# An audio tower on one core: queues of the first loads, gate transfers, and the order of the steps

## The chip, the core and the metric

The kernel runs on one NeuronCore of a Trainium2 chip. The core has five engines with an instruction stream each: TensorE (PE, matrix products), VectorE (DVE), ScalarE (ACT), GpSimd (POOL) and SyncE (SP). They meet only through semaphores. SP, ACT and POOL also issue DMA transfers, which all run on the core's 16 DMA engines. The metric is the device time of one execution in microseconds, the median of several runs.

## The reference

The input `x` is 8 sequences of 750 positions with 64 features. Three blocks follow one another:

```
out = tanh(tanh(x W_in0 + b) W_in1 + b);  out = |core| * out * out
out = tanh(tanh(out W_out1 + b) W_out0 + b)
h   = conv over time, 15 taps, stride 2          # 8 x 375 x 64
h  += causal linear attention(layernorm(h)) / row count
g   = layernorm(h) gate_w + gate_b;  top 2 of 16 experts, softmax weights
moe = sum over experts of weight * (relu(g_in w1[e] + b1[e]) w2[e] + b2[e])
h  += layernorm(layernorm(h) + moe) * gamma + beta
```

Every expert is computed for every position here; the weight of an expert that was not chosen is zero.

## The kernel before

Batches go in pairs, four groups `g` = 0 to 3; the two batches of a pair lie in partitions 0 to 63 and 64 to 127. A step is named by its stage, its group and its number. T (0 to 8) is the tower of tanh layers and the convolution, A (1 to 12) attention, layer norm and gates, `in` and `out` the two products of one expert, b the product that adds `b2`, F (0 to 6) the last layer norm and the store. S are set-up steps, W matmuls on a constant that only keep TensorE busy, E the "early" experts, see below, H an addition of `beta`. The order of all steps on each engine is written out by hand in the strings of `plan` (lines 294 to 333), and every engine walks through its own string; a step that waits holds up everything behind it on its engine.

**The gates' way.** A.12 on PE (line 1023) turns the gates of a group, so that they lie as 96 rows of 125 positions; ACT copies them out of PSUM (line 519). SP writes them to a table `gates_dram` in memory in three transfers of 32 rows (line 363), waits for them, and loads the table back in nine chunks of one or two experts, each row repeated over 64 partitions, one transfer for each batch of the pair (line 379). DVE multiplies the input of an expert with its loaded gate (`gate`, line 846) and `in` (line 1057) reads the product `xg` from a ring of four. From the second group on, SP waits before each chunk until DVE has used the same chunk of the group before. In the middle of the chunks (`ROWS_AT`) come two transfers of gate rows for `b`.

**Early experts.** Of group 0, experts 0 to 3 (`XE` = 4) do not take that way: DVE scales their input per position (line 834), PE turns it (line 896), ACT copies it into `xg` (line 449). Chunks of those experts are not loaded in group 0.

**First loads.** x comes as one transfer for each batch, 125 partitions with a row of 1,536 bytes each (line 343; for group 0 it is cut into 112 and 13 partitions, one batch on SP and one on ACT; the others are all on SP). The taps of the convolution go through a small table in memory and come back as `band`, 125 shifted copies (line 445), all on ACT's queue: ACT waits in its step S0.3 for the small table before it goes on to the first tanh, T0.1 (line 462).

**w1.** The weights `w1` of 16 experts lie in partitions 0 to 63; DVE subtracts their last row from the others in four pieces (line 701), and SP copies each piece to partitions 64 to 127 (line 392).

Of the kernel before, what the change touches and what calls it, by code (L numbers as in the profile page):

```python
# [9 lines left out]
ALU = mybir.AluOpType  # L10
# [16 lines left out]
PIECE = 4  # L27
BIG = 3.4028234663852886e38
# [14 lines left out]
def audio_tower(nc, x, w_in, b_in, w_out, b_out, core, filt, wq, wk, wv, wo,  # L43
# [14 lines left out]
    with ctx:  # L58
# [127 lines left out]
        def conv_banks(g):  # L186
# [24 lines left out]
        ld_b1 = sem("ld_b1")  # L211
        ld_row = sem("ld_row")
# [60 lines left out]
        gates_out = signal("gates_out", NR, 16)  # L273
        gate_all_ready = [signal(f"gate_all_ready{k}", PAIR, 16) for k in range(len(CHUNKS))]
        gate_rows_in = signal("gate_rows_in", PAIR, 16)
# [32 lines left out]
                in3.11 out3.9 in3.12 out3.10 in3.13 out3.11 in3.14 out3.12 in3.15 out3.13 out3.14 out3.15 F3.1""",
            "scalar": """
                S0.0 S0.3 T0.1 T0.2 T1.0 T0.3 T1.1 T0.4 T1.2 T0.5 T2.0 T3.0 A0.1 T0.6 T1.3 T2.1 A0.2 A0.3 T1.4 T2.2  # L310
                A0.4 T3.1 T1.5 T3.2 T1.6 T2.3 T3.3 A0.8 T2.4 A1.1 T3.4 A0.10 T2.5 T3.5 T2.6 T3.6 A0.12 E0.0 A1.2
                in0.0 E0.1 A1.3 E0.2 in0.1 E0.3 A1.4 in0.2 in0.3 in0.4 in0.5 in0.6 A1.8 in0.7 A2.1 A1.10 in0.8
                in0.9 in0.10 A1.12 in0.11 A2.2 in0.12 A2.3 in0.13 A2.4 in0.14 in0.15 in1.0 in1.1 A2.8 F0.2 in1.2
                in1.3 A2.10 A3.1 in1.4 in1.5 in1.6 A2.12 in1.7 A3.2 in1.8 A3.3 in1.9 A3.4 in1.10 in1.11 in1.12
                in1.13 in1.14 in1.15 in2.0 in2.1 A3.8 F1.2 in2.2 in2.3 in2.4 A3.10 in2.5 in2.6 in2.7 A3.12 in2.8
                in2.9 in2.10 in2.11 in2.12 in2.13 in2.14 in2.15 in3.0 in3.1 F2.2 in3.2 in3.3 in3.4 in3.5 in3.6
                in3.7 in3.8 in3.9 in3.10 in3.11 in3.12 in3.13 in3.14 in3.15 F3.2 F3.5""",
            "vector": """
                T0.0 S0.6 S0.4 S0.1 S0.8 T0.2 S0.2 S0.5 S0.14 T0.6 A0.2 T0.8 T1.4 A0.3 S0.10 S0.11 S0.12 S0.13 A0.5
                T1.6 A0.7 T1.8 T2.4 H0.0 T3.4 A0.9 A0.10 A0.11 E0.0 T2.6 E0.1 A1.2 E0.2 T2.8 E0.3 A1.3 T3.6 gate0.4  # L320
                T3.8 gate0.5 gate0.6 A1.5 gate0.7 gate0.8 A1.7 gate0.9 gate0.10 H1.0 gate0.11 A1.9 A1.10 gate0.12
                A1.11 gate0.13 gate0.14 gate0.15 A2.2 A2.3 gate1.0 gate1.1 gate1.2 A2.5 gate1.3 F0.0 A2.7 gate1.4
                F0.2 gate1.5 H2.0 F0.3 A2.9 gate1.6 A2.10 gate1.7 A2.11 gate1.8 F0.4 gate1.9 F0.6 gate1.10 gate1.11
                A3.2 gate1.12 gate1.13 A3.3 gate1.14 gate1.15 A3.5 gate2.0 gate2.1 A3.7 gate2.2 gate2.3 H3.0
                gate2.4 F1.0 gate2.5 F1.2 F1.4 F1.3 gate2.6 gate2.7 A3.9 gate2.8 A3.10 gate2.9 A3.11 gate2.10 F1.6
                gate2.11 gate2.12 gate2.13 gate2.14 gate2.15 gate3.0 gate3.1 gate3.2 gate3.3 gate3.4 F2.0 gate3.5
                F2.2 F2.4 F2.3 gate3.6 gate3.7 gate3.8 F2.6 gate3.9 gate3.10 gate3.11 gate3.12 gate3.13 gate3.14
                gate3.15 F3.0 F3.2 F3.4 F3.3 F3.6""",
            "gpsimd": """
                T0.7 A0.6 T1.7 T2.7 T3.7 A1.6 A2.6 F0.3 A3.6 F1.3 F2.3 F3.3""",  # L330
            "sync": """
                S0.10 S0.11 S0.12 S0.13 A0.12 A1.12 F0.5 A2.12 F1.5 A3.12 F2.5 F3.5""",
# [23 lines left out]
        def _(sp):  # L356
            def stage_a(g, s):
                if s == 12:

                    sp.wait_ge(gates_t_ready.sem, gates_t_ready.after(g, 1))  # L360
                    rows = gates_dram[g].rearrange("b e (r p) -> r b e p", r=NR)
                    for r in range(NR):
                        sp.dma_start(rows[r], gates_t[r * PAIR * E:(r + 1) * PAIR * E, :]).then_inc(gates_out.sem, 16)
                    sp.wait_ge(gates_out.sem, gates_out.after(g, NR))
                    for k, (e0, e1) in enumerate(zip(CHUNKS, CHUNKS[1:] + [E])):
                        if k == ROWS_AT:
                            if g == 0:
# [31 lines left out]
            for b in range(PAIR):  # L399
                load_x(sp, 1, b)  # L400
# [18 lines left out]
        def _(act):  # L419
# [72 lines left out]
            def stage_a(g, s):  # L492
# [615 lines left out]
```

## Time and profile before

| | us |
|---|---|
| three runs | 174.49, 172.58, 172.31 |
| median | 172.58 |
| the profiled execution | 172.13 |
| its span, first to last instruction | 170.1 |
| PE busy in it | 150.2 (88%) |
| DVE busy | 103.6 (61%) |
| ACT busy | 89.3 (52%) |
| DMA, mean over the span | 100 GB/s |

The profile is of one execution. A busy PE is not PE at its peak, since matmuls are pipelined. "DMA share" is the mean busy share of the 16 DMA engines: 0.50 is eight engines' worth. A wait for several semaphores is put down to the one that came last.

### The profile page before, as it was taken

What the parts mean: (1) busy time and instruction counts of PE and PEld (TensorE: products, weight loads), DVE (VectorE), ACT (ScalarE), POOL (GpSimd) and SP (SyncE); (2) the same over time, 40 slices, a digit from 0 to 9 for tenths busy, and PEclk for the clock granted to TensorE, in tenths of its full rate; (3) what the DMA queues carried; (4) which work ended last, traced back from release to release, by engine and by line L of the source; (5) the groups of instructions that cost most, each with busy time, mean ns of one, the idle gap of its engine ahead of it and who ended that gap; (6) DMA issues with size and microseconds to landing.
All of it is one profiled execution on the core that took longest, in us unless ns stands there. A gap on an engine that the chain in (4) does not pass through costs nothing.

```text
span 170.1 us, 4076 instructions
## 1 busy us (share of the span) xinstructions
PE 150.2 (88%) x1532; PEld 83.6 (49%) x1532; DVE 103.6 (61%) x413; ACT 89.3 (52%) x145; POOL 29.2 (17%) x49
## 2 busy tenths in 40 slices
PE   6939899978899999999699999999999969999700
PEld 5825766747754545355354445455544533555300
DVE  0604129598997898535999745868962467540251
ACT  0347686784666455563336554654566536556210
POOL 8990003033033030000330000303000003000030
PEclk9999999999999999999999999999999999999975
DMA  3326366500017930057960237970022798200002
GB/s 106 101 74 181 115 162 103 123 9 0 0 30 194 259 92 0 11 136 191 252 163 0 58 81 211 242 209 0 4 58 73 208 248 215 45 0 4 0 0 45
DMA packets 15112, 17.02 MB, mean 100 GB/s; under 512 B 8174, under 2 KB 11287, under 8 KB 15029
## 3 DMA queue, kind: packets, MB, share of 16 engines
q1 hardware_dynamic: 13789, 16.15, 36.7%
q10 hardware_dynamic: 856, 0.46, 0.9%
q0 software_dynamic: 448, 0.15, 0.7%
q8 instruction: 12, 0.20, 0.5%
q14 instruction: 7, 0.06, 0.1%
HBM read 15.27 MB, written 0.97 MB: 95 GB/s over the span
## 4 chain that ended last, share of the span: by engine, by line
PE 44%; DMA 17%; issue 15%; DVE 8%; SPq 6%; ACT 3%; ACTq 2%; POOL 2%; POOLq 1%; DVEq 0%
PE z L1057 12%; PE y L1071 11%; DMA gate_all<-gates_dram 7%; DMA band<-filt_pad 5%; SPq L379 5%; DMA filt_pad<-filt_row 3%; PE a L987 2%; PE z L945 2%; PE a L973 2%; DMA gates_dram<-gates_t 2%; PE a L1018 2%; PE z L957 2%; PE a L997 2%; PE z L1033 2%; DVE h L755 1%
## 5 line engine op out<-in xcount | busy, mean ns | idle before, releaser
L532 ACT ACTIVATE hid<-z 128x750 f32<-128x750 f32 x64 | 50.5, 796 | 39.0 <-PE z L1057 34.8
L1057 PE MATMUL z<-xg,w_s 64*64 64x375 f32 x512 | 58.3, 481 | 0.3 <-ACT hid L532 0.3
L1071 PE MATMUL y<-hid,w_s 64*64 64x375 f32 x512 | 56.7, 479 | 0.0
L846 DVE TENSOR_TENSOR xg<-xa_t,gate_all 128x375 f32<-128x375 f32 x60 | 32.3, 547 | 25.0 <-PE z L1057 13.7
L1057 PEld LDWEIGHTS z<-xg,w_s 64*64 64x64 f32 x512 | 21.0, 132 | 19.6 <-issue 15.1
L1071 PEld LDWEIGHTS y<-hid,w_s 64*64 64x64 f32 x512 | 21.3, 132 | 18.6 <-issue 15.3
L587 POOL TENSOR_TENSOR stat_A<-stat_A,minus_half 125x6 f32<-125x6 f32 x4 | 6.2, 1561 | 53.6 <-DVE stat_A L760 53.6
L587 POOL TENSOR_TENSOR stat_F<-stat_F,minus_half 125x6 f32<-125x6 f32 x4 | 5.3, 1320 | 56.0 <-DVE stat_F L647 56.0
L593 POOL TENSOR_TENSOR stat_t<-stat_t,minus_half 125x6 f32<-125x6 f32 x4 | 5.9, 1486 | 25.3 <-DVE stat_t L727 25.3
L799 DVE TENSOR_REDUCE y_t<-y 128x375 f32<-128x750 f32 x4 | 3.7, 934 | 6.4 <-PE y L1071 6.4
L1033 PE MATMUL z<-centring,y_t 128*125 128x128 f32 x24 | 3.6, 285 | 4.2 <-DVE y_t L799 4.1
L987 PE MATMUL a<-q_t,ut 64*125 64x375 f32 (+2 forms) x48 | 7.2, 405 | 0.0
L749 DVE SCALAR_TENSOR_TENSOR attn<-a,causal_cap 125x125 f32<-125x125 f32 (+1 forms) x16 | 5.2, 350 | 3.0 <-PE a L987 2.8
L504 ACT ACTIVATE attn<-a 125x250 f32<-125x250 f32 (+1 forms) x16 | 5.1, 328 | 3.4 <-PE a L987 2.3
L755 DVE SCALAR_TENSOR_TENSOR h<-a,stat_t,hres 125x64 f32<-125x64 f32 x24 | 5.0, 277 | 2.0 <-PE a L1003 2.0
L859 PE MATMUL a<-ident 128*128 128x128 f32 x22 | 4.8, 383 | 1.6 <-POOL ident L547 1.6
L637 DVE BATCH_NORM_STATS2 halves_T<-hres 125x6 f32<-125x64 f32 x24 | 3.4, 210 | 4.5 <-ACT hres L489 4.5
L1033 PEld LDWEIGHTS z<-centring,y_t 128*125 128x125 f32 x24 | 2.9, 187 | 6.2 <-issue 4.1
L997 PE MATMUL a<-attn,xv 125*64 125x375 f32 (+2 forms) x48 | 6.0, 382 | 0.0
L818 DVE SCALAR_TENSOR_TENSOR y_out<-scaled,stat_F,h 125x64 f32<-125x64 f32 x24 | 5.0, 279 | 1.4 <-POOL stat_F L587 1.4
L987 PEld LDWEIGHTS a<-q_t,ut 64*125 64x125 f32 x48 | 3.9, 183 | 3.5 <-issue 2.7
L434 ACT ACTIVATE csq_F<-cent_F 125x384 f32<-125x384 f32 x4 | 2.1, 523 | 6.6 <-DVE cent_F L803 6.5
(174 smaller groups left out, 196.2 us busy)
## 6 DMA issues: line engine op xcount, KB each, us to landing
gate_all<-gates_dram SPq DMA_DIRECT2D x54, 187.5 KB, 3.9
x_in<-in_x_dram SPq DMA_DIRECT2D x6, 187.5 KB
gate_all<-gates_dram SPq DMA_DIRECT2D x12, 93.8 KB, 2.8
out_dram<-y_out SPq DMA_DIRECT2D x7, 93.8 KB
w_s<-in_L_ffn_w_dram SPq DMA_DIRECT2D x1, 512.0 KB, 8.8
w_s<-w_s SPq DMA_DIRECT2D x4, 128.0 KB, 2.7
w_s<-in_L_ffn_w_dram SPq DMA_DIRECT2D x1, 504.0 KB
w_last<-last_row SPq DMA_DIRECT2D x1, 504.0 KB
```

Source lines behind the costliest of these rows:

```text
L379: sp.dma_start(gate_all[b * D:(b + 1) * D, e0:e1, :], gates_dram[g, b, e0:e1].partition_broadcast(D))\
L532: act.activation(hid[:, n % HID], z_pair[e % 2][:, :, 0:TO], ACT.Relu).then_inc(hid_ready.sem, 1)
L587: nc.gpsimd.tensor_tensor(stat[k][:, 2, :], stat[k][:, 1, :], minus_half[:], ALU.pow).then_inc(ln_rstd[k].sem, 1)
L593: nc.gpsimd.tensor_tensor(stat_t[g][:, 2, :], stat_t[g][:, 0, :], minus_half[:], ALU.pow).then_inc(ln_rstd["T"].sem, 1)
L749: nc.vector.scalar_tensor_tensor(out=dst, in0=src, scalar=0.0, in1=cap, op0=ALU.max, op1=ALU.min).then_inc(diag_ready.sem, 1)
L755: ins = nc.vector.scalar_tensor_tensor(out=h2[g][:, j, :], in0=a1[0:TOK, j * D:(j + 1) * D], scalar=stat_t[g][:, 2, j:j + 1], in1=hres[g][ ...
L846: nc.vector.tensor_tensor(xg[:, n % XG], xa_t[g % 2][:], gate_all[:, e], ALU.mult).then_inc(xg_ready.sem, 1)
L987: ins = mm((a0, a1)[b][0:TOK, at:at + (NR - m) * TOK], ut[g][f, m * TOK:(m + 1) * TOK], q_t[f, m * TOK:TO], start=True, stop=True)
L997: ins = mm(a0[b * D:(b + 1) * D, m * TOK:TO], xv1[g][:, PAIR * m + b, :], attn[:, b, at[m]:at[m] + (NR - m) * TOK], start=m == 0, stop=m = ...
L1033: ins = mm(z[0][0][0:TOK, r * P:(r + 1) * P], y_t[:, r * TOK:(r + 1) * TOK], centring[:], start=True, stop=True)
L1057: ins = mm(z[e % 2][b][q, 0:TO], w1_s[f, e, q], xg[f, n % XG], start=True, stop=True)
L1071: ins = mm(y[h][b * D:(b + 1) * D, 0:TO], w2_s[q, e, :], hid[q, (E * g + e) % HID, b], start=e == 0, stop=e == E - 1)
```

## The change

- The taps' small table and `band` move from ACT's queue to SP's, ahead of `w_out` and of x of the groups 2 and 3; one batch of x of the groups 1 to 3 moves from SP to ACT.
- The gates of a group are written to memory in one transfer instead of three, each chunk is loaded by one transfer for both batches instead of two, whose source has three levels: 2 batches, 64 repeats, a row; the gate rows come in one transfer, two chunks later (`ROWS_AT` 4 to 6), and wait for b of the group before, not of the one before that.
- `XE` goes from 4 to 0: all inputs of group 0 take the way through memory. Steps E leave the plan.
- `w1` of experts 0 to 7 lies in the lower and of 8 to 15 in the upper partitions; two subtractions over 127 partitions replace four over 63, and four copies bring each half to the other side.
- `b2` and the gate rows lie in 64 partitions; both products of b add into the first bank of `y`.
- The plan's strings are written anew. On PE, T2.0 comes before T0.5, and T3.4, A1.2, T2.5, A1.3, T3.5, T2.6 and A1.4 lie between A0.12 and in0.0. On DVE, gate0.0 to gate0.3 come after T1.8 and A1.3, F2.6 between gate3.14 and gate3.15. On SP, A2.12 comes before the store F0.5.

```diff
-ROWS_AT = 4
-XE = 4
+ROWS_AT = 6
+XE = 0
+HALF = 8
...
-        gates_out = signal("gates_out", NR, 16)
-        gate_all_ready = [signal(f"gate_all_ready{k}", PAIR, 16) for k in range(len(CHUNKS))]
-        gate_rows_in = signal("gate_rows_in", PAIR, 16)
+        gates_out = signal("gates_out", 1, 16)
+        gate_all_ready = [signal(f"gate_all_ready{k}", 1, 16) for k in range(len(CHUNKS))]
+        gate_rows_in = signal("gate_rows_in", 1, 16)
...
             "tensor": """
+                T0.0 S0.8 W0.3 T0.1 S0.1 W0.2 S0.2 T0.2 S0.7 T0.3 T1.0 T0.4 T2.0 T0.5 T1.1 T0.6 A0.1 T2.1 A0.2 T1.2
+                T2.2 A0.3 T3.0 A0.4 T1.3 A0.5 T3.1 T2.3 T1.4 T3.2 T2.4 A0.8 A0.9 T1.5 T3.3 T1.6 A1.1 A0.12 T3.4
+                A1.2 T2.5 A1.3 T3.5 T2.6 A1.4 in0.0 T3.6 A1.5 in0.1 in0.2 out0.0 in0.3 out0.1 out0.2 out0.3 in0.4
...
             "vector": """
+                T0.0 S0.4 S0.1 S0.6 S0.2 S0.8 T0.2 S0.5 T0.6 A0.2 T0.8 S0.14 A0.3 S0.10 A0.5 T1.4 A0.7 T2.4 S0.11
+                A0.9 A0.10 A0.11 T1.6 T3.4 A1.2 H0.0 T1.8 A1.3 gate0.0 gate0.1 gate0.2 gate0.3 A1.5 gate0.4 gate0.5
...
+                gate3.5 F1.6 gate3.6 gate3.7 gate3.8 gate3.9 gate3.10 F2.3 gate3.11 gate3.12 gate3.13 F2.4 gate3.14
+                F2.6 gate3.15 F3.0 H3.0 F3.2 F3.3 F3.4 F3.6""",
...
             "sync": """
-                S0.10 S0.11 S0.12 S0.13 A0.12 A1.12 F0.5 A2.12 F1.5 A3.12 F2.5 F3.5""",
+                S0.10 S0.11 S0.12 S0.13 A0.12 A1.12 A2.12 F0.5 A3.12 F1.5 F2.5 F3.5""",
...
-                    rows = gates_dram[g].rearrange("b e (r p) -> r b e p", r=NR)
-                    for r in range(NR):
-                        sp.dma_start(rows[r], gates_t[r * PAIR * E:(r + 1) * PAIR * E, :]).then_inc(gates_out.sem, 16)
-                    sp.wait_ge(gates_out.sem, gates_out.after(g, NR))
+                    sp.dma_start(bass.AP(gates_dram, g * PAIR * E * TO, [[TOK, NR], [TO, PAIR * E], [1, TOK]]),
+                                 gates_t[:]).then_inc(gates_out.sem, 16)
+                    sp.wait_ge(gates_out.sem, gates_out.after(g, 1))
...
-                            if g >= 2:
-                                sp.wait_ge(b2_added.sem, b2_added.after(g - 2, 1))
-                            for b in range(PAIR):
-                                sp.dma_start(gate_rows[b * D:b * D + E, g % 2, :], gates_dram[g, b])\
-                                    .then_inc(gate_rows_in.sem, 16)
+                            if g:
+                                sp.wait_ge(b2_added.sem, b2_added.after(g - 1, 1))
+                            sp.dma_start(gate_rows[0:PAIR * E, g % 2, :], gates_dram[g].rearrange("b e t -> (b e) t"))\
+                                .then_inc(gate_rows_in.sem, 16)
...
-                        for b in range(PAIR):
-                            sp.dma_start(gate_all[b * D:(b + 1) * D, e0:e1, :],
-                                         gates_dram[g, b, e0:e1].partition_broadcast(D))\
-                                .then_inc(gate_all_ready[k].sem, 16)
+                        src = bass.AP(gates_dram, (g * PAIR * E + e0) * TO, [[E * TO, PAIR], [0, D], [1, (e1 - e0) * TO]])
+                        sp.dma_start(gate_all[:, e0:e1, :].rearrange("p e t -> p (e t)"), src)\
+                            .then_inc(gate_all_ready[k].sem, 16)
...
             load_x(sp, 0, 0, (0, SPLIT, TOK))
+            sp.dma_start(filt_pad[0:1, MID:MID + TAPS], filt.unsqueeze(0)).then_inc(ld_filt, 16)
...
+            load_x(sp, 1, 0)
+            sp.wait_ge(ld_filt, 48)
+            shifts = bass.AP(filt_pad, 0, [[1, TOK], [1, BANDW]])
+            sp.dma_start(band[:, 0:BANDW], shifts).then_inc(ld_band, 16)
             for b in range(PAIR):
                 sp.dma_start(w_tok[b * D:(b + 1) * D, 2:4, b * D:(b + 1) * D],
                              w_out.rearrange("n d m -> d n m")).then_inc(ld_out, 16)
             for g in (2, 3):
-                for b in range(PAIR):
-                    load_x(sp, g, b)
+                load_x(sp, g, 0)
...
-                    nc.vector.tensor_tensor(w1_s[0:DX, es], w1_s[0:DX, es], w1_last[:, es], ALU.subtract).then_inc(w1_ready, 1)
+                    nc.vector.tensor_tensor(w1_s[0:P - 1, es], w1_s[0:P - 1, es], w1_last[0:P - 1, es], ALU.subtract).then_inc(w1_ready, 1)
...
                 elif s == 4:
                     dve.wait_ge(ln_cent["F"].sem, ln_cent["F"].after(g, 1))
+                    if g:
+                        dve.wait_ge(y_out_ready.sem, y_out_ready.after(g - 1, PAIR))
...
-                    ins = mm(y[b][f, 0:TO], b2_s[f, :], gate_rows[f, g % 2], start=False, stop=False)
+                    ins = mm(y[0][b * D:(b + 1) * D, 0:TO], b2_s[:, b, :], gate_rows[:, g % 2], start=False, stop=False)
```

## Rows read from the trace of the kernel before

**Rows 1.** The page: PE's line, then PE, DMA share and GB/s in 40 slices.

```profile
PE 150.2 (88%) x1532; PEld 83.6 (49%) x1532; DVE 103.6 (61%) x413; ACT 89.3 (52%) x145; POOL 29.2 (17%) x49
PE   6939899978899999999699999999999969999700
DMA  3326366500017930057960237970022798200002
GB/s 106 101 74 181 115 162 103 123 9 0 0 30 194 259 92 0 11 136 191 252 163 0 58 81 211 242 209 0 4 58 73 208 248 215 45 0 4 0 0 45
```

**Rows 2.** PE's timeline, two `in` steps one expert apart: start us, us.

```profile
128.09 0.81 PE L1057 MATMUL z<-xg,w_s 64*64 64x375 f32 x8
129.35 0.81 PE L1057 MATMUL z<-xg,w_s 64*64 64x375 f32 x8
```

**Rows 3.** Waits of the whole run: us in total, times, longest us.

```profile
DVE xg L846 <- DMA gate_all<-gates_dram: 10.9, 9, 2.3
ACT buf_b L462 <- DMA filt_pad<-filt_row: 4.7, 1, 4.7
PE z L1033 <- DVE y_t L799: 4.1, 3, 1.5
PE y L927 <- ACT buf_b L462: 2.6, 1, 2.6
```

**Rows 4.** DMA issues by line: count, KB each, median us from issue to landing.

```profile
gate_all<-gates_dram SPq DMA_DIRECT2D x54, 187.5 KB, 3.9
x_in<-in_x_dram SPq DMA_DIRECT2D x6, 187.5 KB
gate_all<-gates_dram SPq DMA_DIRECT2D x12, 93.8 KB, 2.8
out_dram<-y_out SPq DMA_DIRECT2D x7, 93.8 KB
gates_dram<-gates_t SPq DMA_DIRECT2D x12, 15.6 KB, 1.7
```

**Rows 5.** Windows: stretch; us; PE, PEld, DVE, ACT, POOL busy; PEclk; DMA share; GB/s.

```profile
17.00:18.00 1.00, 1.00 (x10) 1.00 (x11) 0.00 (x0) 0.17 (x1) 0.00 (x0) 1.00 0.33 121
57.00:58.00 1.00, 1.00 (x20) 0.51 (x16) 0.97 (x7) 0.54 (x2) 0.00 (x0) 1.00 0.93 255
166.50:169.50 3.00, 0.00 (x0) 0.00 (x0) 0.03 (x1) 0.00 (x0) 0.00 (x0) 0.50 0.30 64
```

**Rows 6.** SP's timeline: group 0's first gate transfers and the chunks of group 3.

```profile
46.93 1.25 SPq L363 DMA_DIRECT2D gates_dram<-gates_t  x3
49.27 1.12 SPq L379 DMA_DIRECT2D gate_all<-gates_dram  x2
...
128.42 5.35 SPq L379 DMA_DIRECT2D gate_all<-gates_dram  x8
133.81 1.04 SPq L372 DMA_DIRECT2D gate_rows<-gates_dram  x2
134.90 6.20 SPq L379 DMA_DIRECT2D gate_all<-gates_dram  x10
```

**Rows 7.** The end on DVE, from the last sum over `y` to the output.

```profile
159.84 0.94 DVE L799 TENSOR_REDUCE y_t<-y 128x375 f32<-128x750 f32 x1 [6.38 <-PE y L1071]
165.27 1.26 DVE L818 SCALAR_TENSOR_TENSOR y_out<-scaled,stat_F,h 125x64 f32<-125x64 f32 x6 [1.43 <-POOL stat_F L587]
```

**Rows 8.** PE's lines: the turns of the early experts, all 12 of them.

```profile
L896 PE MATMUL y<-ident,xe 125*128 125x125 f32 x12 | 2.1, 286 | 0.6 <-ACT hres L489 0.6
```

**Rows 9.** PE's timeline: T0.5, T2.0 (reads x of group 2), T3.4, T2.5, T3.5, A0.12.

```profile
19.69 1.55 PE L957 MATMUL a<-conv_w,buf_b 125*128 125x122 f32 x12 [0.45 <-DVE conv_w L684]
21.08 0.81 PE L911 MATMUL z<-ident,x_in 125*128 125x125 f32 x6
...
38.54 1.47 PE L945 MATMUL y<-w_tok,buf_a 128*125 128x128 f32 x12
...
42.20 1.53 PE L957 MATMUL z<-conv_w,buf_b 125*128 125x122 f32 x12
43.57 1.50 PE L957 MATMUL y<-conv_w,buf_b 125*128 125x122 f32 x12
...
46.07 0.27 PE L1023 MATMUL a<-ident,gates 125*96 125x125 f32 x1
```

**Rows 10.** DVE's timeline: the four pieces of `w1`, and one product with a gate.

```profile
28.89 2.49 DVE L701 TENSOR_TENSOR w_s<-w_s,w_last 63x512 f32<-63x512 f32 x4
...
128.97 0.55 DVE L846 TENSOR_TENSOR xg<-xa_t,gate_all 128x375 f32<-128x375 f32 x1 [0.64 <-PE z L1057]
```

More of the change, by code:

```diff
@@ L211, in audio_tower @@
         ld_b1 = sem("ld_b1")
+        last_blank = sem("last_blank")
         ld_row = sem("ld_row")
@@ L318, in audio_tower @@
-            "vector": """
[L319 to L328, printed above, removed]
+                T0.0 S0.8 W0.3 T0.1 S0.1 W0.2 S0.2 T0.2 S0.7 T0.3 T1.0 T0.4 T2.0 T0.5 T1.1 T0.6 A0.1 T2.1 A0.2 T1.2
@@ new lines, in audio_tower @@
+                out3.2 in3.5 out3.3 in3.6 out3.4 in3.7 out3.5 in3.8 out3.6 in3.9 out3.7 in3.10 out3.8 in3.11 b3.0
+                in3.12 out3.9 out3.10 in3.13 out3.11 in3.14 out3.12 in3.15 out3.13 out3.14 out3.15 F3.1""",
+            "scalar": """
+                S0.0 T0.1 T0.2 T0.3 T1.0 T0.4 T2.0 T0.5 T1.1 T0.6 A0.1 T2.1 A0.2 T1.2 A0.3 T2.2 A0.4 T3.0 T1.3 T3.1
+                T2.3 T1.4 A0.8 T3.2 T1.5 A0.10 T3.3 T1.6 A0.12 A1.1 T2.4 A1.2 T3.4 T2.5 A1.3 T3.5 T2.6 A1.4 T3.6
+                in0.0 in0.1 in0.2 in0.3 in0.4 A1.8 in0.5 in0.6 A2.1 A1.10 in0.7 in0.8 A1.12 A2.2 in0.9 in0.10 A2.3
+                A2.4 in0.11 in0.12 in0.13 in0.14 in0.15 in1.0 A2.8 in1.1 in1.2 A2.10 in1.3 F0.2 in1.4 in1.5 A3.1
+                A2.12 in1.6 A3.2 in1.7 in1.8 A3.3 in1.9 in1.10 A3.4 in1.11 in1.12 in1.13 in1.14 in1.15 in2.0 A3.8
+                in2.1 F1.2 in2.2 in2.3 in2.4 in2.5 A3.10 in2.6 in2.7 in2.8 A3.12 in2.9 in2.10 in2.11 in2.12 in2.13
+                in2.14 in2.15 in3.0 in3.1 in3.2 in3.3 in3.4 in3.5 in3.6 F2.2 in3.7 in3.8 in3.9 in3.10 in3.11 in3.12
+                in3.13 in3.14 in3.15 F3.2 F3.5""",
@@ L389, in setup @@
             def setup(_, s):
-                sp.wait_ge(w1_ready, s - 9)
-                es = slice(PIECE * (s - 10), PIECE * (s - 9))
-                sp.dma_start(w1_s[D:P, es], w1_s[0:D, es]).then_inc(ld_copy[s - 10], 16)
+                k = s - 10
+                sp.wait_ge(w1_ready, k % 2 + 1)
+                here, there = (slice(0, D), slice(D, P)) if k < 2 else (slice(D, P), slice(0, D))
+                lo = PIECE * (k % 2)
+                sp.dma_start(w1_s[there, HALF + lo:HALF + lo + PIECE], w1_s[here, lo:lo + PIECE]).then_inc(ld_copy[k], 16)
             load_x(sp, 0, 0, (0, SPLIT, TOK))
+            sp.dma_start(filt_pad[0:1, MID:MID + TAPS], filt.unsqueeze(0)).then_inc(ld_filt, 16)
+            sp.wait_ge(filt_zero, 1)
+            sp.dma_start(filt_pad[0:1, 0:MID], filt_row[:, 0:MID]).then_inc(ld_filt, 16)
+            sp.dma_start(filt_pad[0:1, MID + TAPS:ROW], filt_row[:, 0:ROW - MID - TAPS]).then_inc(ld_filt, 16)
             sp.wait_ge(zeroed, 1)
@@ L404, in _ @@
             for g in (2, 3):
-                for b in range(PAIR):
-                    load_x(sp, g, b)
+                load_x(sp, g, 0)
             sp.dma_start(last_row[:], w1[:, DX, :]).then_inc(ld_row, 16)
-            sp.dma_start(w1_s[DX:D].rearrange("h e f -> h (e f)"), b1.rearrange("e f -> (e f)").unsqueeze(0)).then_inc(ld_b1, 16)
-            sp.dma_start(w1_s[0:DX], w1[:, 0:DX, :].rearrange("e h f -> h e f")).then_inc(ld_w1, 16)
+            for b in range(PAIR):
+                es, at, one = slice(b * HALF, (b + 1) * HALF), slice(b * D, b * D + DX), slice(b * D + DX, (b + 1) * D)
+                sp.dma_start(w1_s[one, 0:HALF].rearrange("h e f -> h (e f)"),
+                             b1[es].rearrange("e f -> (e f)").unsqueeze(0)).then_inc(ld_b1, 16)
+                sp.dma_start(w1_s[at, 0:HALF], w1[es, 0:DX, :].rearrange("e h f -> h e f")).then_inc(ld_w1, 16)
             sp.wait_ge(ld_row, 16)
-            sp.dma_start(w1_last[:].rearrange("h e f -> h (e f)"),
-                         last_row[:].rearrange("e f -> (e f)").partition_broadcast(DX)).then_inc(ld_w1, 16)
+            sp.wait_ge(last_blank, 1)
+            for b in range(PAIR):
+                sp.dma_start(w1_last[b * D:b * D + DX].rearrange("h e f -> h (e f)"),
+                             last_row[b * HALF:(b + 1) * HALF].rearrange("e f -> (e f)").partition_broadcast(DX)).then_inc(ld_w1, 16)
             sp.dma_start(w2_s[:], w2.rearrange("e f h -> f e h")).then_inc(ld_w2, 16)
@@ L424, in _ @@
             act.dma_start(bias_row[:], b_out[0].unsqueeze(0).unsqueeze(0).broadcast_to([1, NR * PAIR, D])).then_inc(ld_row_b, 16)
+            load_x(act, 1, 1)
             act.wait_ge(warm, 1)
             act.activation(scratch[:, 1:2], scratch[:, 0:1], ACT.Tanh).then_inc(warm, 1)
-            act.dma_start(filt_pad[0:1, MID:MID + TAPS], filt.unsqueeze(0)).then_inc(ld_filt, 16)
-            act.wait_ge(filt_zero, 1)
-            act.dma_start(filt_pad[0:1, 0:MID], filt_row[:, 0:MID]).then_inc(ld_filt, 16)
-            act.dma_start(filt_pad[0:1, MID + TAPS:ROW], filt_row[:, 0:ROW - MID - TAPS]).then_inc(ld_filt, 16)
+            for g in (2, 3):
+                load_x(act, g, 1)
             def square(k, g):
@@ L517, in stage_a @@
                     if g:
-                        act.wait_ge(gates_out.sem, gates_out.after(g - 1, NR))
+                        act.wait_ge(gates_out.sem, gates_out.after(g - 1, 1))
                     act.copy(gates_t[:], a1[0:NJ * E, 0:TOK]).then_inc(gates_t_ready.sem, 1)
@@ L840, in gate @@
                     k = CHUNKS.index(e)
-                    dve.wait_ge(gate_all_ready[k].sem, gate_all_ready[k].after(g - (e < XE), PAIR))
+                    dve.wait_ge(gate_all_ready[k].sem, gate_all_ready[k].after(g - (e < XE), 1))
                 if n == XE or g and e == 0:
@@ L1056, in expert_in @@
                         q = slice(h * D, (h + 1) * D)
-                        ins = mm(z[e % 2][b][q, 0:TO], w1_s[f, e, q], xg[f, n % XG], start=True, stop=True)
+                        ins = mm(z[e % 2][b][q, 0:TO], w1_s[f, (e + HALF * b) % E, q], xg[f, n % XG], start=True, stop=True)
                 ins.then_inc(z_done.sem, 1)
@@ L1063, in expert_out @@
                     pe.wait_ge(ld_w2, 16)
-                    pe.wait_ge(xe_ready, XE)
+                    pe.wait_ge(hres_ready.sem, hres_ready.after(NG - 1, 1))
                     pe.wait_ge(ld_b2, 16 * PAIR)
```

63 lines of the change are left out of this document (24 added, 39 removed).

## The prediction, on record before the change was run

> **What bounds the kernel now.** I read the page first. PE is busy for 150.2 of 170.1 us, and its slices are full from about 47 us to 160 us, the experts' stretch [rows 1]: outside it there is little to gain. Next PE's timeline: the `in` steps of neighbouring experts start 1.26 us apart, one `in` and one `out` of 0.63 us each, back to back [rows 2]. Then the waits, for what PE still loses: 4.1 us in three waits on the sum before F.1, and 2.6 us before T0.2, where ACT itself had stood for 4.7 us on the taps' small table [rows 3]. DVE waits 10.9 us for loaded gates, yet no `in` of PE waits for DVE: that wait is covered.
>
> The cover is the point to look at. An expert needs 128 partitions x 375 gates x 4 bytes = 192 KB every 1.26 us, 152 GB/s on end. A chunk of two experts is two transfers of 187.5 KB [rows 4], and in group 3 nine such pairs are issued between 128.4 and 141.1 us [rows 6]. While they run, 0.93 of the 16 DMA engines are busy and move 255 GB/s [rows 5]. So the way of the gates has less than a factor of two in hand.
>
> **How many engines a transfer gets.** The windows show that not all transfers use all engines. The loads of x (125 partitions) hold the busy share at 0.33 with 121 GB/s, and the two last stores (125 partitions as well) hold it at 0.30: 5 of 16 is 0.31. The gate loads (64 partitions) reach 0.93 [rows 5]. 125 divides evenly among 5, and 64 among 16. I read this as: a transfer is dealt out along the outermost level of its access patterns, to the largest number of engines that divides it. Both old gate patterns have 64 outermost. The new source pattern has 2 outermost (the batches), then 64 repeats, then the row. Dealt out along 2, the transfer runs on two engines. No row here shows a large transfer with a short outermost level, so this is a reading, not a measurement; the price of it is so large that it decides the forecast.
>
> The Trainium skill states this rule in its page "DMA: Bandwidth & Descriptors" (section "Why a DMA increments its semaphore by 16 and not by 1"): the largest number up to 16 that divides the slowest level of both patterns. The share of 0.33 at 125 partitions agrees; for the new pattern the rule gives 2, too.
>
> **The gate loads, worked out for two engines.** Per busy engine the x loads move 121 / (16 x 0.33) = 22.9 GB/s in pieces of 1,536 bytes, the stores 64 / (16 x 0.30) = 13.3 GB/s in pieces of 256 bytes [rows 5]: 67.0 and 19.2 ns a piece, so 0.0373 ns per byte and 9.6 ns fixed. A gate piece of 3,000 bytes (two experts) then takes 122 ns, one of 1,500 bytes 66 ns. A group has two chunks of one expert and seven of two, 64 pieces each per engine: 64 x (2 x 66 + 7 x 122) ns = 63 us, four groups 252 us. Bounds: without the fixed part 229 us; at the gate loads' own rate now, 255 / (16 x 0.93) = 17.1 GB/s, where 15 busy engines share the memory, 359 us. I take 252, since few busy engines are what the x rows show.
>
> At this rate two experts take 7.8 us to load and 2.5 us to compute, so PE, ACT and DVE wait for nearly every chunk, and the experts' stretch is a row of loads. The sum, in us of the span:
>
> - First chunk issued at 44. It is at 49.27 now, 3.2 after A0.12 [rows 6, 9]. In the new order T3.4, T2.5 and T3.5 (4.5 us of PE) lie behind A0.12 instead of before it, and ACT's wait goes; against that T2.0, which needs x of group 2, now stands ahead of T0.5. Bounds 38 and 47.
> - 1.7 for start and landing, the time that a small gate write takes [rows 4]; then 252 of loads.
> - Three times between groups 4.1: the write of the next gates is on three engines at most (outermost level 3), two of which are the loaded ones, and lands only when they have drained (1.7), then SP issues (5.35 / 8 = 0.67 [rows 6]) and the first chunk starts (1.7). Together 12.2.
> - 3.0 for the store of group 0, which is issued ahead of group 3's chunks: 2 x 93.8 KB at 64 GB/s [rows 4, 5].
> - The end, 18.1: gate3.14 0.55 [rows 10]; F2.6 behind it waits until the store of group 1 has landed, and that lies behind the last chunks on the same engines (3.0 + 1.7, less 0.5 of cover); its own 1.26 [rows 7]; gate3.15 0.55; the last expert 1.3; then 170.1 - 159.84 = 10.3 from the last sum to the end [rows 7].
>
> 44 + 1.7 + 252 + 12.2 + 3 + 18.1 = 331 of span. The profiled execution was 172.13 with a span of 170.1, so 2.0 more: **333 us**; its own time stands 0.3% below the median of 172.58.
>
> **The other edits**, which hide behind that or are small.
> - E leaves: 12 turns, 2.1 us of PE [rows 8]; DVE's four scalings become four products of 0.55 [rows 10]. It makes group 0's first four experts wait for memory. Covered now by E itself; afterwards by T3.4 to A1.4, some 8 us.
> - Taps and `band` to SP: frees 2.6 us of PE [rows 3]. Queued behind SP's new wait for the small table are `w_out` and x of groups 2 and 3, so T0.3 and T2.0 may come later. Between -2.6 and +2.
> - `w1`: two subtractions instead of four, 1.25 of 2.49 us less on DVE [rows 10], beside PE's work: 0. The copies keep their bytes and number.
> - One write instead of three and one issue a chunk instead of two: some 6 us a group less of SP's issuing [rows 6], which only matters where SP is the limit: 0.
> - b: two products as before, 0. F.3 ahead of F.4 at the end: the scaling moves under POOL's power, about -0.1.
> - A second `in`, or A2.8, before F0.1 and F2.1: up to -2.7 of the 4.1 us [rows 3].
>
> **Rivals.**
> 1. *The transfer is dealt out over all engines*, by the 128 partitions that it writes. For it: a destination of 128 divides by 16, and bytes and piece sizes stay as they are. Against it: the loads of x, whose both sides have 125, can't tell which side counts. Then -2.6, -2.1 and -2 of the edits above remain, 0.5 back for T2.0: 166. It decides at the number of engines: 152 GB/s at 24.6 GB/s each is 6.2, so from seven engines on PE never waits. Chance 0.14. The same page of the Trainium skill speaks for the edit itself ("Rules for kernel authors"): two transfers to disjoint halves of the partitions only serialize, so one of 128 partitions should be used. No run here shows such a pair replaced; by that rule alone the time would be this rival's.
> 2. *All engines, but the head gains nothing*: x of groups 1 to 3 shares five engines, still busy at 17 us [rows 5], and T2.0 holds T0.5 at 19.7 or later [rows 9]. Left are E and F.1 against a round trip through memory that shows: 170, chance 0.04.
> 3. *Something between*, such as four engines: 126 us of loads, some 205 in all. Chance 0.02.
>
> The forecast has 0.80.
>
> **How the numbers follow.** The range covers the forecast's own bounds: 229 us of loads, a start at 38 and a shorter end give about 290; loads at 19 GB/s per engine give 400. It leaves out rivals 1 to 3 (0.20). Two per cent, 3.5 us, is about what a measurement can tell here, the three runs being 1.3% apart. Faster: rival 1, 0.14; within 2%: rival 2, 0.04; slower: the forecast and rival 3, 0.82.
>
> **What would show it.** Right: in the experts' stretch the DMA share stays near 0.13 (2 of 16) at about 50 GB/s; DVE's largest wait is for `gate_all`, some 200 us; a 375 KB transfer lands more than 7 us after the one before. The step on the start: A0.12 before 42 us. The step on the end: F2.6 waiting for a store. Wrong: a DMA share above 0.5 with single transfers of 375 KB, and PE full from 46 us on; then the edits of the head decide.

## The result, and the profile after

The changed kernel takes 329.89 us (median of 10 runs, 328.74 to 330.35), the kernel before in the same series 173.63 (172.31 to 175.81): a ratio of 1.901, 95% interval 1.895 to 1.906. The forecast was 333, 290 to 400. The profiled execution took 329.47 with a span of 327.7, and its times are used below.

First the page's slices after, beside [rows 1] of before: PE and DMA in tenths, the granted clock, GB/s.

```profile
PE   7999996573794956573858374576356655563770
PEclk9999998759567795779698777767977557758776
DMA  3461021111111111111110111111111111111111
GB/s 92 137 173 35 18 55 37 51 52 56 51 55 52 40 39 51 50 58 51 53 54 36 43 51 50 56 51 61 49 54 33 51 51 56 53 53 58 58 26 23
```

PE, full from 47 to 160 us before, now has gaps in nearly every slice, and the DMA row is a string of ones: from the seventh slice on the transfers use between one and two tenths of the engines and never stop. PE works in bursts, at a mean granted clock of 0.79 (0.98 before). A window says it exactly (us; busy us and count of PE, PEld, DVE, ACT, POOL; clock, DMA share, GB/s): PE is busy for 61% of it. [rows 5] had a share of 0.93 at 255 GB/s for the loads of the same bytes:

```profile
60.00:260.00 200.00, 121.85 (x896) 51.68 (x897) 60.28 (x252) 45.04 (x72) 10.49 (x7) 0.76 0.14 50
```

0.14 of 16 engines is 2.2, at 50 GB/s. The waits (total, number, longest) show who pays, against the 10.9 us that DVE waited for gates before [rows 3], when PE had no wait for `xg`:

```profile
DVE xg L855 <- DMA gate_all<-gates_dram: 178.5, 34, 8.1
PE z L1063 <- DVE xg L855: 90.7, 32, 5.8
```

DVE's products now follow the landings one by one. From its timeline (start, duration, instruction, idle time before it and what ended it; `issue` stands where the profile shows nothing that was waited for): the first two chunks of group 0, then the last chunk of a group and the first of the next, three times, and the end of the kernel with the last sum over `y`:

```profile
55.55 0.55 DVE L855 TENSOR_TENSOR xg<-xa_t,gate_all 128x375 f32<-128x375 f32 x1 [5.07 <-DMA gate_all<-gates_dram]
59.60 0.55 DVE L855 TENSOR_TENSOR xg<-xa_t,gate_all 128x375 f32<-128x375 f32 x1 [3.50 <-DMA gate_all<-gates_dram]
...
112.70 1.01 DVE L855 TENSOR_TENSOR xg<-xa_t,gate_all 128x375 f32<-128x375 f32 x2 [5.94 <-DMA gate_all<-gates_dram]
120.77 0.55 DVE L855 TENSOR_TENSOR xg<-xa_t,gate_all 128x375 f32<-128x375 f32 x1 [7.06 <-DMA gate_all<-gates_dram]
...
177.74 1.01 DVE L855 TENSOR_TENSOR xg<-xa_t,gate_all 128x375 f32<-128x375 f32 x2 [5.87 <-DMA gate_all<-gates_dram]
185.94 0.55 DVE L855 TENSOR_TENSOR xg<-xa_t,gate_all 128x375 f32<-128x375 f32 x1 [3.47 <-issue]
...
243.45 0.55 DVE L855 TENSOR_TENSOR xg<-xa_t,gate_all 128x375 f32<-128x375 f32 x1 [5.96 <-DMA gate_all<-gates_dram]
253.21 0.55 DVE L855 TENSOR_TENSOR xg<-xa_t,gate_all 128x375 f32<-128x375 f32 x1 [8.10 <-DMA gate_all<-gates_dram]
...
310.33 0.55 DVE L855 TENSOR_TENSOR xg<-xa_t,gate_all 128x375 f32<-128x375 f32 x1 [6.13 <-issue]
312.36 1.26 DVE L827 SCALAR_TENSOR_TENSOR y_out<-scaled,stat_F,h 125x64 f32<-125x64 f32 x6 [1.48 <-DMA out_dram<-y_out]
...
317.19 0.94 DVE L806 TENSOR_REDUCE y_t<-y 128x375 f32<-128x750 f32 x1 [3.11 <-PE y L1077]
```

A chunk of one expert takes 59.60 - 55.55 = 4.05 us, one of two (112.70 - 59.60) / 7 = 7.59. Two experts cost PE 2.5 us [rows 2], so the loads set the pace.

### The profile page after: what moved, and what is told of

The parts are those of the page before. It is cut to its first block, busy times and chain, and to the rows that moved or that the text cites. A ratio compares the mean times of both kernels' runs of the same rounds, so it can differ in the third digit from the quotient of the medians.

```text
span 327.7 us, 4004 instructions
## 1 busy us (share of the span) xinstructions
PE 208.9 (64%) x1518; PEld 102.2 (31%) x1518; DVE 100.4 (31%) x411; ACT 87.1 (27%) x141; POOL 30.5 (9%) x50
## 3 DMA queue, kind: packets, MB, share of 16 engines
q1 hardware_dynamic: 12802, 16.48, 15.1%
## 4 chain that ended last, share of the span: by engine, by line
DMA 60%; SPq 17%; issue 9%; PE 6%; DVE 5%; ACT 1%; POOL 1%; POOLq 0%; DVEq 0%; ACTq 0%
DMA gate_all<-gates_dram 44%; DMA gates_dram<-gates_t 14%; SPq L379 8%; SPq L350 5%; DMA w_tok<-in_L_tok_W_out_dram 3%; SPq L372 2%; PE z L1063 1%; DVE xg L855 1%; PE y L1077 1%; PE z L920 1%; PE a L954 1%; PE z L945 1%; POOLq L59 0%; POOL stat_A L594 0%; POOL stat_F L594 0%
## 5 line engine op out<-in xcount | busy, mean ns | idle before, releaser
L1063 PE MATMUL z<-xg,w_s 64*64 64x375 f32 x512 | 78.8, 698 | 100.7 <-DVE xg L855 90.7
L855 DVE TENSOR_TENSOR xg<-xa_t,gate_all 128x375 f32<-128x375 f32 x64 | 33.7, 547 | 188.1 <-DMA gate_all<-gates_dram 178.5
L1077 PE MATMUL y<-hid,w_s 64*64 64x375 f32 x512 | 69.5, 626 | 0.0
L1063 PEld LDWEIGHTS z<-xg,w_s 64*64 64x64 f32 x512 | 22.9, 181 | 142.2 <-issue 136.0
L1077 PEld LDWEIGHTS y<-hid,w_s 64*64 64x64 f32 x512 | 27.4, 176 | 30.9 <-issue 27.7
L1006 PE MATMUL a<-attn,xv 125*64 125x375 f32 (+2 forms) x48 | 7.2, 443 | 0.7 <-ACT attn L510 0.7
L1042 PE MATMUL z<-centring,y_t 128*125 128x128 f32 x24 | 5.0, 363 | 1.2 <-DVE y_t L806 1.2
L1006 PEld LDWEIGHTS a<-attn,xv 125*64 125x64 f32 x48 | 3.7, 157 | 5.2 <-issue 2.4
L1042 PEld LDWEIGHTS z<-centring,y_t 128*125 128x125 f32 x24 | 4.2, 255 | 3.5 <-issue 3.5
L868 PEld LDWEIGHTS a<-ident 128*128 128x128 f32 x20 | 4.5, 326 | 1.7 <-POOL ident L553 1.6
```

What stands on the lines that cost most here:

```text
L855: nc.vector.tensor_tensor(xg[:, n % XG], xa_t[g % 2][:], gate_all[:, e], ALU.mult).then_inc(xg_ready.sem, 1)
L868: mm(a0[:, 0:P], ident[:], ident[:], start=True, stop=True)
L1006: ins = mm(a0[b * D:(b + 1) * D, m * TOK:TO], xv1[g][:, PAIR * m + b, :], attn[:, b, at[m]:at[m] + (NR - m) * TOK], start=m == 0, stop=m = ...
L1042: ins = mm(z[0][0][0:TOK, r * P:(r + 1) * P], y_t[:, r * TOK:(r + 1) * TOK], centring[:], start=True, stop=True)
L1063: ins = mm(z[e % 2][b][q, 0:TO], w1_s[f, (e + HALF * b) % E, q], xg[f, n % XG], start=True, stop=True)
L1077: ins = mm(y[h][b * D:(b + 1) * D, 0:TO], w2_s[q, e, :], hid[q, (E * g + e) % HID, b], start=e == 0, stop=e == E - 1)
```

## The experiments

My theory: the source of the new load has 2 as its outermost level, so the transfer runs on two engines. Rival A: the new step orders, or the write of the gates, hold the loads back. Rival B: one transfer into 128 partitions is slow as such, because of its destination or because all pieces read one row. All further kernels with two loads a chunk have the changed kernel as their base. Kernels 2, 3, 4 and 11 were executed once each; 3, 4 and 11 bring other gates to part of the partitions, so only their times and rows count. A ratio is to the kernel before in the same series.

**1. Two loads a chunk put back**, all else of the change kept:

```diff
-src = bass.AP(gates_dram, ..., [[E * TO, PAIR], [0, D], [1, (e1 - e0) * TO]])
-sp.dma_start(gate_all[:, e0:e1, :].rearrange("p e t -> p (e t)"), src)
+for b in range(PAIR):
+    sp.dma_start(gate_all[b * D:(b + 1) * D, e0:e1, :],
+                 gates_dram[g, b, e0:e1].partition_broadcast(D))
```

> The changed kernel with its gate loads alone put back to two transfers a chunk, 64 partitions each. Theory (the outermost level of the source, 2, puts the single transfer on two engines): all of the loss goes; DMA share in the experts' stretch above 0.8, DVE's wait for gate_all under 20 us, and 168 to 171 us: the first chunk is issued at 48.4 as in the changed kernel, 0.9 earlier than before, E's 2.1 us of PE are gone, but the first four experts wait for memory. Rival A (the new step orders or the write of the gates hold the loads back, not their pattern): it stays above 250 us.

Measured: 170.71 us (170.52 to 171.94), ratio to before 0.986, interval 0.975 to 0.997. The loss is gone, and DVE waits 7.0 us for loaded gates instead of 178.5. Rival A falls. Rows of this run stand ahead of 5 and under 11, where they are needed.

**2. The single load alone, in the kernel before.**

> The kernel before with one edit of the change alone: one transfer a chunk, batches outermost. Theory: 320 to 345 us, DMA share about 0.13 in the experts' stretch; a 375 KB transfer lands 7.6 us after the one before it. Rival A (it takes the new step orders too): within 10 us of 173.

Measured: 314.81 us. This one edit makes the loss. It is 15.1 us less than the whole change. That fits E: here group 0 loads four experts fewer, in three chunks, two of 4.05 and one of 7.59, which makes 15.7. No run sets E apart from the other edits.

**3. Four rows outermost instead of two.**

```diff
-[[E * TO, PAIR], [0, D], [1, (e1 - e0) * TO]]
+[[TO, 4], [0, P // 4], [1, (e1 - e0) * TO]]
```

> The changed kernel with the source of each gate load written as 4 rows, each repeated 32 times, instead of 2 rows repeated 64 times; the same 128 pieces of the same bytes into the same partitions, but three quarters of the partitions get the gates of other experts. Theory (engines = outermost level): four engines, DMA share about 0.25, 3.8 us between the landings of two chunks of two experts, loads of 4 x 30.7 = 123 us and about 205 us in all. Rival B (one transfer into 128 partitions is slow as such, for its destination or because all pieces read one row): it stays at 320 to 335 us.

**4. The two levels exchanged.**

```diff
-[[E * TO, PAIR], [0, D], [1, (e1 - e0) * TO]]
+[[0, D], [E * TO, PAIR], [1, (e1 - e0) * TO]]
```

> The changed kernel with the two levels of the source of each gate load exchanged: 64 repeats outermost, the two batches under them, still one transfer of 128 partitions a chunk; so the partitions get the batches in turn and half of them the gates of the other batch. Theory: 16 engines, DMA share above 0.8, 168 to 171 us, within 2 us of the kernel with two transfers a chunk. Rival B (one transfer into 128 partitions is slow as such): 320 to 335 us.

Measured: 211.59 us with four rows, 169.48 with the levels exchanged. One window each, in the columns of above: kernel 2, kernel 3, and kernel 4 in the last group's loads.

```profile
60.00:260.00 200.00, 111.58 (x856) 49.45 (x857) 59.00 (x229) 43.94 (x69) 7.32 (x5) 0.71 0.14 51
```

```profile
60.00:180.00 120.00, 99.09 (x984) 48.17 (x988) 64.89 (x264) 48.95 (x77) 10.49 (x7) 0.93 0.25 92
```

```profile
130.00:140.00 10.00, 9.65 (x119) 5.10 (x115) 5.09 (x12) 4.92 (x8) 0.26 (x1) 1.00 0.85 301
```

Pieces, bytes and partitions are the same in all three; only the outermost level differs. With 2, 4 and 64 there, the share is 0.14, 0.25 and up to 0.85. Rival B falls. The rule of the Trainium skill's page "DMA: Bandwidth & Descriptors" (section "Why a DMA increments its semaphore by 16 and not by 1"), the largest number up to 16 that divides the slowest level of both patterns, agrees with all three: 2/16 is 0.125, 4/16 is 0.25, and 64 gives all 16. Kernel 3 came 6.6 us above its estimate; its loads of two experts land about 3.9 us apart instead of 3.8, and the rest of the difference was not taken apart.

**What is left in the head.** Kernel 1 is 1.4% better than the kernel before, some 2.4 us, where rival 1 of the prediction had put 166. Its rows: from PE's timeline, W0.3, T0.3's first products and A0.12; from DVE's, the wait ahead of T0.3; and a window.

```profile
5.59 0.94 PE L869 MATMUL a<-ident 128*128 128x128 f32 x6
...
17.23 0.90 PE L937 MATMUL y<-buf_b,w_tok 64*64 64x188 f32 x8 [4.58 <-DVE buf_b L720]
45.58 0.31 PE L1033 MATMUL a<-ident,gates 125*96 125x125 f32 x1
```

```profile
16.14 0.16 DVE L668 SCALAR_TENSOR_TENSOR core_abs<-vec_cols 128x1 f32<-128x1 f32 x1 [5.17 <-DMA w_tok<-in_L_tok_W_out_dram]
```

```profile
16.00:20.00 4.00, 2.77 (x23) 2.17 (x24) 1.64 (x6) 1.20 (x2) 0.00 (x0) 0.50 0.49 116
```

`w_out`, which now stands behind the wait for the small table on SP's queue, while ACT's queue has x of three groups under way, lands at about 16 us, and PE stands (is idle and waits) 4.6 us for it. After that stand the granted clock is 0.50 (1.2 GHz). Three runs ask which queue is to blame.

**5. `w_out` right behind `w_in` on SP**, ahead of x of group 1 and `band`:

> The changed kernel with two gate loads a chunk, and w_out issued on SP right behind w_in, ahead of x of group 1 and of band. In the run with two loads a chunk w_out was issued at 6.0 us and landed at 16.0; PE stood 4.6 us for it and A0.12 came at 45.6. Theory (the new order on SP's queue makes the head late): w_out lands by 11, PE's wait shrinks below 1.5 us, A0.12 comes by 42.5, and the time is 167 to 168. Rival (the three loads of x on ACT's queue hold the same engines, whatever SP's order): w_out lands at 14 or later and the time stays at 170 to 171.

**6. ACT's x of groups 2 and 3 later:**

> The changed kernel with two gate loads a chunk, and ACT's loads of x of groups 2 and 3 (with the bias row's) issued after its T0.1, at about 10 us instead of 4.6; SP's order as in the changed kernel. Theory (SP's order makes w_out late): w_out still lands at 13 or later, 169 to 171 us. Rival (ACT's x takes the engines): w_out lands by 12 and the time is 167 to 168.

**7. Both:**

> Both edits: w_out right behind w_in on SP, and ACT's x of groups 2 and 3 after T0.1. By either theory w_out lands by 10 and PE no longer stands for it; 166 to 168 us, if x of group 2, now later, does not hold T2.0 (PE reads it at about 22 us).

Measured: 5 gave 169.39 us (four executions: 165.91, 169.36, 169.43, 169.86), 6 gave 169.09 (168.42 to 169.32; ratio 0.972, 0.963 to 0.982), 7 gave 170.05 (169.38 to 170.28; 0.977, 0.968 to 0.987). In all three profiles the stand for `w_out` is gone. Yet A0.12 came at 44.9, 44.1 and 44.2, not by 42.5, and all executions but one of 5 took over 168 us, where 166 to 168 had been expected of an early `w_out`. So the theories were at best half of it. PE's timeline of 5, and A0.12 in 6 and in 7:

```profile
5.98 1.65 PE L869 MATMUL a<-ident 128*128 128x128 f32 x6
...
8.50 0.90 PE L937 MATMUL y<-buf_a,w_tok 64*64 64x188 f32 x8 [0.87 <-DMA w_tok<-in_L_tok_W_in_dram]
13.23 2.92 PE L883 MATMUL a<-bias_row,ones 1*125 1x384 f32 x4
16.08 0.91 PE L937 MATMUL y<-buf_b,w_tok 64*64 64x188 f32 x8
44.90 0.31 PE L1033 MATMUL a<-ident,gates 125*96 125x125 f32 x1
```

```profile
44.07 0.31 PE L1034 MATMUL a<-ident,gates 125*96 125x125 f32 x1
```

```profile
44.16 0.31 PE L1034 MATMUL a<-ident,gates 125*96 125x125 f32 x1
```

From 10 us on PE is not idle here, it is slow: T0.1's 8 products take 0.90 us and S0.7 2.92. In the kernel before the same instructions took 0.55 and 1.55. The pace changes at about 21 us. The profiles of 6 and 7 are as slow in the head. At that pace PE comes to T0.3 only at about 16 us, so the three times do not tell what an early `w_out` is worth; kernel 9 below, at the fast pace with the order of 5, stands 0.18 us for it. What the edit of 6 alone does at the fast pace is not shown. Two runs ask whether PE's short stand for `w_in`, which now lands at 8.5 behind three small loads, keeps it slow. Against that speaks W0.3, which ran ahead of the stand: its six products took 1.65 us here and 0.94 in kernel 1.

**8. `w_in` ahead of the small loads, too:**

> As the run with w_out first, with w_in (and w_out behind it) also ahead of the three small loads of the taps on SP's queue, so that w_in is issued at 2.0 us as before the change and not at 3.5. In that run PE stood 0.9 us for w_in at 7.6 us and then worked at half the pace of the kernel before until about 22 us (the 8 matmuls of T0.1 0.90 us, before 0.55; those of S0.7 2.92 us, before 1.55). Theory (the stand ahead of T0.1 keeps PE from its fast level): w_in lands by 7.2, T0.1 takes 0.55 again, A0.12 comes by 41.5 and the time is 165 to 166. Rival (the level does not hang on that stand): T0.1 stays at 0.90 us and the time at 168 to 170.

**9. Kernel 5 with more idle turns (W, products on a constant) ahead of T0.1:**

```diff
-T0.0 S0.8 W0.3 T0.1 ...
+T0.0 S0.8 W0.6 T0.1 ...
```

> As the run with w_out first, with six instead of three idle turns of PE (W0) ahead of T0.1, so that PE is busy until w_in lands at 8.5; the queues are left alone. Theory: PE reaches its fast level by about 8 us, T0.1 takes 0.55 us, A0.12 comes by 42.5 and the time is 165.5 to 166.5. Rival: T0.1 stays at 0.90, 168 to 170.

Measured: 8 gave 167.03 us (165.97 to 168.98; ratio 0.960, 0.953 to 0.966), 9 gave 166.00 (165.38 to 168.86; 0.957, 0.950 to 0.963), the lowest median of all, though the intervals of 8, 9 and 10 overlap. The profile of 9:

```profile
5.49 1.60 PE L869 MATMUL a<-ident 128*128 128x128 f32 x12
...
8.38 0.55 PE L937 MATMUL y<-buf_a,w_tok 64*64 64x188 f32 x8 [1.29 <-DMA w_tok<-in_L_tok_W_in_dram]
11.51 1.52 PE L883 MATMUL a<-bias_row,ones 1*125 1x384 f32 x4 [0.41 <-DVE w_vo L688]
13.21 0.55 PE L937 MATMUL y<-buf_b,w_tok 64*64 64x188 f32 x8 [0.18 <-DVE buf_b L720]
40.87 0.31 PE L1033 MATMUL a<-ident,gates 125*96 125x125 f32 x1
```

At the fast pace, with `w_out` early, A0.12 comes at 40.87: four microseconds before kernel 5's, and 5.2 before the 46.07 of [rows 9], of which 4.5 are the steps that the new order puts behind it. But the profiled execution of 8, one of those near 169, has no stand ahead of T0.1 and is slow all the same:

```profile
6.23 1.65 PE L869 MATMUL a<-ident 128*128 128x128 f32 x6
7.81 0.91 PE L937 MATMUL y<-buf_a,w_tok 64*64 64x188 f32 x8
44.17 0.31 PE L1033 MATMUL a<-ident,gates 125*96 125x125 f32 x1
```

And 9 stood 1.29 us there and was fast. So this stand does not decide. The added turns are not shown to decide either: the 12 products of W0.6 in 9 took 1.60 us, 0.13 each, so they were fast already when the first six ran, which kernel 5 has, too, and took 1.65 for. Behind a longer stand the pace was lost: kernel 4's PE was fast in W0.3, stood 2.04 us ahead of T0.1, and then had a granted clock of 0.50:

```profile
5.53 0.94 PE L868 MATMUL a<-ident 128*128 128x128 f32 x6
8.50 0.91 PE L936 MATMUL y<-buf_a,w_tok 64*64 64x188 f32 x8 [2.04 <-DMA w_tok<-in_L_tok_W_in_dram]
```

```profile
9.00:10.00 1.00, 1.00 (x17) 0.41 (x9) 0.00 (x0) 0.53 (x1) 1.00 (x3) 0.50 0.43 147
```

One more on this:

**10. Kernel 8 with seven idle turns at the start and six ahead of T0.1.**

> As the run with w_in first, with two more idle turns of PE at the very start (seven instead of five) and six instead of three ahead of T0.1: PE is then busy from 1.6 us until T0.1 without a stand. The two runs with w_in first and with six turns each had some executions near 166 and some near 169, and their profiles differ in T0.1's 8 matmuls (0.91 and 0.55 us). Theory (PE's early work raises the level, and more of it does so each time): all executions lie at 165 to 167, T0.1 at 0.55 us. Rival (it goes by execution, whatever PE did before): the two groups are there again, at 165 to 166.5 and 168.5 to 169.5.

Measured: 166.99 us (165.89, 166.21, 166.83, 167.16, 167.49, 168.09; ratio 0.963, 0.958 to 0.969). T0.1 took 0.55 us, as the theory had it. The group near 169 is gone, but the times are spread over 2.2 us, three of them above the theory's 167, and no better than 9's. The profile shows a second loss: after stands of 0.41 us ahead of S0.7 and 0.34 for x the granted clock falls to 0.50, and T0.4 takes 2.59 us, 1.55 in kernel 9.

```profile
14.41 1.45 PE L921 MATMUL z<-ident,x_in 125*128 125x125 f32 x6 [0.34 <-DMA x_in<-in_x_dram]
15.65 2.59 PE L955 MATMUL a<-w_tok,buf_c 128*125 128x128 f32 x12
```

```profile
16.00:17.00 1.00, 1.00 (x7) 1.00 (x6) 0.10 (x1) 0.74 (x1) 0.00 (x0) 0.50 0.74 138
```

That more early work of PE makes the fast pace likelier would fit these times, but it is not shown; what starts it in one execution and not in another stays open.

**11. More on the loads:** why kernel 4, with one load, moved more than kernel 1, with two. The edit is against kernel 1.

```diff
-gates_dram[g, b, e0:e1].partition_broadcast(D)
+bass.AP(gates_dram, ..., [[0, D // 2], [E * TO, PAIR], [1, (e1 - e0) * TO]])
```

> The changed kernel with two gate loads a chunk, 64 partitions each, but every load takes its pieces from both batches' rows in turn, so that half of the partitions get the gates of the other batch. The single load with 64 outermost, which reads both rows in turn, moved 301 GB/s at a share of 0.85 (22 GB/s per busy engine) between 130 and 140 us, two loads of one row each 220 GB/s at 0.80 (17 GB/s). If it is the number of rows that the engines read at once, this run shows 21 to 23 GB/s per busy engine in the last group's loads; if it is one transfer against two, 16.5 to 18. The time is 168 to 171 us either way, since the loads are covered.

Measured: 169.62 us. The window of 130 to 140 us, for kernel 1 and for this one (kernel 4's stands above):

```profile
130.00:140.00 10.00, 9.65 (x118) 5.24 (x114) 4.18 (x9) 4.67 (x6) 1.27 (x1) 1.00 0.80 220
```

```profile
130.00:140.00 10.00, 9.65 (x118) 5.09 (x110) 4.93 (x11) 4.92 (x8) 0.42 (x1) 1.00 0.84 225
```

225 / (16 x 0.84) = 16.7 GB/s per busy engine, as with two loads of one row each (17.2), against 22.1 with one load. So it is the one transfer, not the rows that are read, as far as one execution of each can tell.

## Why the prediction was right, and where not

- **The engines.** Right, and shown: the one edit makes the loss (2), undoing it takes the loss away (1), and the share follows the outermost level (2 to 4).
- **The loads, 252 us.** Measured 4 x (2 x 4.05 + 7 x 7.59) = 244.9. The piece's price was close: 7.59 / 64 = 119 ns against 122 for 3,000 bytes, 4.05 / 64 = 63 against 66. That few busy engines are best priced by the x rows held; at the gate loads' old rate per engine it would have been 359.
- **Between groups, 12.2 and 3.0 for the store.** From the last chunk of a group to the first of the next it is 8.07, 8.20 and 9.76 us; less 4.05 for that chunk's own load, 4.0, 4.2 and 5.7, in sum 13.9 against 15.2. The wait of the gates' write behind the last chunks was worth what it was put at; the store about half, if the 1.6 us by which the third gap is longer are its price.
- **The end, 18.1.** 327.7 - 310.33 = 17.4, but so near in part by luck. F2.6 did wait for a store, for the 1.48 us ahead of `y_out` at 312.36 where the sum had 4.2; and from the last product with a gate to the last sum over `y`, at 317.19, it is 3.1 us where I had put 1.3 for the last expert.
- **The start, 44 plus 1.7, failed.** The first chunk was issued at 48.40, outside the 47 that I had as the bound. The first gates would have landed by 45.7 plus one chunk; they landed at 55.55, and 55.55 - 4.05 is 51.5. T0.3 and A0.12, then DVE's wait for `w_out`, then SP's write and the first issue, from the timelines of PE, DVE and SP:

```profile
16.97 0.91 PE L936 MATMUL y<-buf_b,w_tok 64*64 64x188 f32 x8 [0.77 <-DVE buf_b L719]
...
44.92 0.31 PE L1032 MATMUL a<-ident,gates 125*96 125x125 f32 x1
```

```profile
15.88 0.16 DVE L667 SCALAR_TENSOR_TENSOR core_abs<-vec_cols 128x1 f32<-128x1 f32 x1 [2.87 <-DMA w_tok<-in_L_tok_W_out_dram]
```

```profile
45.55 0.81 SPq L363 DMA_DIRECT2D gates_dram<-gates_t  x1
48.40 22.30 SPq L379 DMA_DIRECT2D gate_all<-gates_dram  x6
```

 I had A0.12 before 42, and the 44 less the 3.2 behind A0.12 put it at 40.8: of the 5.8 us, 4.1 are its own, 0.3 lie from there to the issue, and 1.4 in start and landing, 3.1 instead of 1.7. The step named what is queued behind SP's new wait, `w_out` among it, and feared for T0.3, but priced the whole at +2 at most. In the changed kernel's profile `w_out` lands at 15.9 us, yet PE stands only 0.77 us ahead of T0.3, since it runs at the slow pace until about 22 us, a term that the sum lacked. The two costs do not add. With neither, A0.12 is at 40.87 (9); with only the slow pace, at 44.1 to 44.9 (5 to 8); with `w_out` late, and the clock at 0.50 behind the stand for it, at 45.58 (1); with `w_out` late and the slow pace, at 44.92.
- **The sum.** 51.5 + 244.9 + 13.9 + 17.4 = 327.7. Against the 331 of the forecast: 5.8 more at the start, 7.1, 1.3 and 0.7 less in the others. That the total is within 1% is in part luck: errors of opposite sign.
- **The small edits**, as kernel 1 shows them: in PE's waits the sum ahead of F.1 costs 1.2 us (4.1 before), and in0.0 does not wait for its gates: their way through memory is covered but for 0.4 us in two later `in`. E's 2.1 and F.1's 2.9 would make 5.0; the span is 1.4 shorter, 168.7, so I reckon that the head takes some 3.6 back. That is rival 2, 170 us, with its place mistaken: in kernel 1 not x of group 2 holds the head but `w_out`.
- **Rival 1**, all engines and 166 us, is what kernel 9 reaches with 166.00, with `w_out` early and at the fast pace.

## What to carry to other kernels

Two loads joined into one are only joined well if the outermost level still divides among many engines: here 64 gave a share of up to 0.93, 125 of 0.33 [rows 5], 4 of 0.25 and 2 of 0.14. It went from 64 to 2, and a transfer that had a factor of less than two in hand fell to an eighth of its engines. Read the share of busy engines in a window of one kind of transfer; shares near 2/16, 4/16 or 5/16 tell the number of engines at once. And a load moved to another queue has to be followed behind everything that the queue then waits for, and beside everything that another queue has put on the same engines.

## What the runs showed that I had not expected

- One transfer into 128 partitions, on all 16 engines, moves 301 GB/s (22.1 per busy engine) where two of 64 partitions move 220 to 225 (17). The Trainium skill's page "DMA: Bandwidth & Descriptors" advises it in its "Rules for kernel authors"; the runs agree, so long as the outermost level divides among enough engines. Here it shows nothing in time, 169.48 us against 169.62 (11), since PE covers the loads.
- PE's pace in the first 22 us differs between executions: 8 equal products take 0.55 or 0.90 us. In the profiles of 1, 4 and 9 the fast pace is there by 5.6 us; in that of 8 it comes at about 21 us, though PE works from 6.2 us on without a stand. I put the two groups of times of 5 and of 8, near 166 and near 169, down to this, but one execution of each has a trace. The granted clock's column reads 1.00 at the slow pace in the run below (kernel 5), and 0.50 in kernel 1 after its stand, with the same 0.90 us. There the durations say more than the column.

```profile
16.00:20.00 4.00, 4.00 (x29) 3.26 (x29) 0.36 (x2) 1.98 (x3) 0.00 (x0) 1.00 0.50 116
```
